# Second attention's rounds: the choice of experts woven into the older group's output on VectorE

### What is the reference?

```python
probs = softmax(concat([attn, sink_col]))             # second attention
out = probs[..., :t] @ v + probs[..., t:] * v_null
h = h + out
x = layernorm(h)
logits = x @ router_w.T + router_b                    # mixture of experts
probs = softmax(logits)
topk_p, topk_i = top_k(probs, 2)
gates = sum(onehot(topk_i) * topk_p[..., None], axis=1)
```

### What was edited?

In rounds 4 to 9 one function takes the place of `result(t - 2)` and `choose(t - 4)`. It holds the same operations on the same data; those of the two functions take turns, and `after(1)` or `after(2)` waits for all but the last one or two operations. It stands where `result` stood, so `units(t)` comes after both. `s_both` and then `s_r` are incremented at its end. Rounds 2, 3, 10 and 11 keep the old functions.

```diff
--- before.py
+++ after.py
@@ -1159,6 +1159,71 @@
                         after()
                         v.tensor_scalar(mv2[:, g, :, 1], mv2[:, g, :, 1], LN_EPS, None, ALU.add).then_inc(s_r, 1)
 
+                    def result_and_choice(n, q):
+                        g = n % 2
+                        rows = xr[:, q % RING, :, :]
+                        best, less = rows[:, :, C + 2], rows[:, :, C + 3]
+
+                        def out_row(s):
+                            hr = h[:, J * n + s, :]
+                            step(v.scalar_tensor_tensor(hr, bank[5][:, s * C:(s + 1) * C], rden1[:, s:s + 1], hr, ALU.mult, ALU.add))
+
+                        def row_stats(s):
+                            step(v.bn_stats(st2[:, s, :], h[:, J * n + s, :]))
+
+                        def row_moments(s):
+                            step(v.bn_aggr(mv2[:, g, s, :], st2[:, s, :]))
+
+                        dve.wait_ge(s_l, n + 1)
+                        step(v.tensor_tensor(den[:, :], rsum[:, g, :], esink[:, g, :], ALU.add))
+                        dve.wait_ge(s_ls, q + 1)
+                        step(v.scalar_tensor_tensor(wk[:, :, :], lg[:, :, :], 0.0, e_b, ALU.is_equal, ALU.mult))
+                        after(1)
+                        step(v.reciprocal(rden1[:, :], den[:, :]))
+                        after(1)
+                        step(v.tensor_reduce(red[:, :], wk[:, :, :], AX.X, ALU.min))
+                        dve.wait_ge(s_q, n + 1)
+                        dve.wait_ge(s_hx, n + 1)
+                        after(1)
+                        out_row(0)
+                        after(1)
+                        step(v.tensor_scalar(rows[:, :, C + 1], red[:, :], float(E), None, ALU.add))
+                        step(v.tensor_copy(rows[:, :, C], tok_id[:, SET * q:SET * q + SET]))
+                        step(v.tensor_tensor(hot2[:, 0, :, :], e_b, over(red[:, :]), ALU.is_equal))
+                        out_row(1)
+                        out_row(2)
+                        dve.wait_ge(s_le, q + 1)
+                        after(2)
+                        step(v.scalar_tensor_tensor(pm[:, :, :], hot2[:, 0, :, :], -2.0, pe_[:, :, :], ALU.mult, ALU.add))
+                        step(v.tensor_reduce(posf[:, 0, :], pe_[:, :, :], AX.X, ALU.add))
+                        out_row(3)
+                        after(2)
+                        step(v.tensor_reduce(red[:, :], pm[:, :, :], AX.X, ALU.max))
+                        after(2)
+                        step(v.reciprocal(best, posf[:, 0, :]))
+                        row_stats(0)
+                        after(2)
+                        step(v.tensor_tensor(wk[:, :, :], pm[:, :, :], over(red[:, :]), ALU.is_equal))
+                        after(2)
+                        step(v.scalar_tensor_tensor(less, red[:, :], 1.0, best, ALU.subtract, ALU.mult))
+                        row_stats(1)
+                        after(2)
+                        step(v.tensor_tensor(wk[:, :, :], wk[:, :, :], e_b, ALU.mult))
+                        row_stats(2)
+                        row_stats(3)
+                        after(2)
+                        step(v.tensor_reduce(red[:, :], wk[:, :, :], AX.X, ALU.min))
+                        row_moments(0)
+                        row_moments(1)
+                        after(2)
+                        step(v.tensor_tensor(hot2[:, 1, :, :], e_b, over(red[:, :]), ALU.is_equal))
+                        row_moments(2)
+                        row_moments(3)
+                        after(2)
+                        v.tensor_tensor(both[:, :, :], hot2[:, 0, :, :], hot2[:, 1, :, :], ALU.add).then_inc(s_both, 1)
+                        after()
+                        v.tensor_scalar(mv2[:, g, :, 1], mv2[:, g, :, 1], LN_EPS, None, ALU.add).then_inc(s_r, 1)
+
                     def row_offset(n):
                         g = n % 2
                         dve.wait_ge(s_s, n + 1)
@@ -1260,13 +1325,15 @@
                         if t < NG:
                             row_spread(t)
                             moments(t)
-                        if 2 <= t <= NG + 1:
+                        if t == 4:
+                            dve.wait_ge(s_ids, 16)
+                        if 4 <= t <= NG + 1:
+                            result_and_choice(t - 2, t - 4)
+                        elif 2 <= t <= NG + 1:
                             result(t - 2)
                         if t < NG:
                             units(t)
-                        if 4 <= t <= NG + 3:
-                            if t == 4:
-                                dve.wait_ge(s_ids, 16)
+                        if NG + 2 <= t <= NG + 3:
                             choose(t - 4)
                         if t in GATE_AT:
                             kind_gate(GATE_AT[t])
```

### What did one profiled run look like?

How to read it: one execution, slowest core, us unless ns; L and a number is a source line. 1 busy time by engine, 2 the same in 40 slices (tenths; PEclk the granted TensorE clock), 3 DMA queues, 4 the chain that set the end, 5 groups by cost and what they waited for, 6 DMA issues and landing times. The chain is left out here.

```text
span 670.5 us, 14058 instructions
## 1 busy us (share of the span) xinstructions
PE 492.4 (73%) x3870; PEld 403.9 (60%) x3871; DVE 404.8 (60%) x1592; ACT 360.0 (54%) x1002; POOL 271.6 (41%) x449
## 2 busy tenths in 40 slices
PE   5677894565675586687888796736599999999930
PEld 1655674234553445566676685622499999999920
DVE  5745454376998987984578789674233343343415
ACT  3154342697688977556767665410355556656510
POOL 2032160354434235341312767777044444454430
PEclk9578889777888757998988998755799999999975
DMA  8500000000000000006000011116477776777129
GB/s 239 156 1 2 2 2 2 1 0 0 1 1 2 0 0 2 1 1 253 4 1 1 33 37 42 45 50 200 160 186 194 192 203 189 186 201 193 57 74 302
DMA packets 44145, 53.98 MB, mean 81 GB/s; under 512 B 9950, under 2 KB 28643, under 8 KB 43836
## 3 DMA queue, kind: packets, MB, share of 16 engines
q1 hardware_dynamic: 37468, 42.69, 22.4%
q0 software_dynamic: 4608, 8.54, 3.7%
q10 hardware_dynamic: 2016, 2.13, 1.1%
HBM read 41.56 MB, written 12.81 MB: 81 GB/s over the span
## 5 line engine op out<-in xcount | busy, mean ns | idle before, releaser
L1518 POOL DMA_INDIRECT ys_rows<-yo,dest x80 | 78.6, 983 | 99.1 <-POOLq L1515 84.2
L1814 ACT ACTIVATE early_weights<-acc,work 128x128 f32<-128x128 f32 x320 | 86.9, 383 | 56.0 <-ACTq L1811 56.0
L2141 PE MATMUL acc<-w_all,early_weights 128*128 x640 | 85.0, 281 | 1.9 <-issue 0.8
L2130 PE MATMUL acc<-xT,work 128*128 128x128 f32 x640 | 80.2, 280 | 1.8 <-PEq L2126 1.8
L2141 PEld LDWEIGHTS acc<-w_all,early_weights 128*128 128x128 f32 x640 | 77.5, 191 | 6.1 <-issue 4.0
L1556 ACT ACTIVATE signs<-act,neg_t 128x512 bf16<-128x512 f32 (+1 forms) x108 | 68.9, 641 | 18.6 <-POOL neg_t L1416 12.4
L2130 PEld LDWEIGHTS acc<-xT,work 128*128 128x128 f32 x640 | 76.3, 195 | 3.2 <-issue 3.0
L716 POOL DMA_INDIRECT xs_rows<-xr,posi x64 | 63.0, 984 | 25.7 <-issue 17.0
L1344 DVE COPY xT<-acc 128x256 f32<-128x256 f32 x40 | 17.0, 424 | 71.1 <-DVEq L1343 71.1
L148 POOL TENSOR_TENSOR rstd<-mv,cst 128x3 f32<-128x3 f32 x8 | 6.9, 868 | 90.8 <-POOLq L147 88.4
L1859 PE MATMUL acc<-ident,kept 128*128 128x128 f32 x120 | 21.2, 340 | 25.1 <-DVEq L1063 15.5
(11 more groups left out here) (321 smaller groups left out, 1217.9 us busy)
## 6 DMA issues: line engine op xcount, KB each, us to landing
work<-in_w1b SPq DMA_DIRECT2D x74, 258.0 KB, 2.9
xg<-xs_rows SPq DMA_DIRECT2D x80, 66.0 KB, 2.1
w_all<-in_w SPq DMA_DIRECT2D x1, 4096.0 KB, 13.8
w_all<-ys_rows SPq DMA_DIRECT2D x16, 256.0 KB, 6.3
code_r<-in_ids SPq DMA_DIRECT2D x1, 2048.0 KB, 8.3
out<-h SPq DMA_DIRECT2D x16, 128.0 KB, 2.8
work<-in_w1b ACTq DMA_DIRECT2D x6, 258.0 KB
ys_rows<-yo,dest POOLq DMA_INDIRECT x80
```

The costliest lines, as they stand in the source:

```text
L1518: nc.gpsimd.indirect_dma_start(ys_dram[:, :], bass.IndirectOffsetOnAxis(dest[:, m, n:n + 1], 0), yo[:, m, n, :], None, bounds_check=TOPK * ...
L1814: m = nc.scalar.activation(hid[:, at, c, :], acc[:, at, c * P:(c + 1) * P], ACT.Gelu, bias=w1b[:, n, FF + c:FF + c + 1])
L2130: t = nc.tensor.matmul(acc[:, at, c * P:(c + 1) * P], w1b[:, n, c * P:(c + 1) * P], xT[:, at, :], start=True, stop=True)
L2141: t = nc.tensor.matmul(acc[:, at, 0:P], hid[:, at, c, :], w2_all[:, bass.ds(row // REGION, 1), c, :].rearrange("p a c -> p (a c)"), start= ...
```

### What were the times without the change?

| what | value |
|---|---|
| time, median of 3 runs | 667.48 us (667.34 to 667.92) |
| the profiled execution's own time | 673.35 us |
| its span | 670.5 us |
| VectorE busy | 404.8 us (60%) |
| TensorE busy | 492.4 us (73%) |
| ScalarE busy | 360.0 us (54%) |
| GpSimd busy | 271.6 us (41%) |

### What was predicted before the run?

The prediction took VectorE's work to bound the second attention's late rounds. It set 0.5 to 0.9 us carried into round 8 against 0.7 us lost at GpSimd's power, a sum near zero: 667.1 us, range 665.3 to 668.7 us.

### What happened to the run time?

New time over old: 0.9936, so faster.

The changed kernel takes 664.71 us (median of 19 runs); the kernel before, run beside it, 667.92 us (19 runs). The ratio is 0.9936, with a 95% interval from 0.9913 to 0.996: 2.7 to 5.8 us less. Two of the 19 runs of the changed kernel fell in a slower state; the ratio leaves them out, so it is not the quotient of the two medians (0.9952). The forecast was 667.1 us and most likely no change.

The account below looks back on a forecast made before the run.

Parts of the forecast that it names:

- The step that failed: Second attention, rounds before round 6: they wait for kind projections that the weave hardly moves, so little is gained there.
- carried into round 8: Saving of the rounds before round 8 that reaches it: 0.5 to 0.9 us.
- The size of the weave: VectorE's result and choice in late rounds: 4.7 us woven instead of 5.6, about 0.9 us saved a round.
- way to a faster end: Tighter weave, 1.5 us saved a round, about 665.3 us; faster by over 0.2% had chance 0.26.
- The later units: Units follow the choice, 2 us later within the round; ScalarE's normalization and TensorE's next states wait, round 7 perhaps too.
- the bound given: Round 6 gains 0.8 us at most, because the units come later.
- Rounds 8 and 9: Round 8's saving ends in a wait for scores; round 9's earlier choice meets a busy queue, GpSimd's power starts 1.3 us later.
- this loss: Round 9: the variance comes last and delays GpSimd's power by 1.3 us, standing still absorbs about 0.6: 0.7 us lost.

### Why was the prediction wrong?

The prediction was 667.1 us with no change likeliest; the measured ratio is 0.9936, 2.7 to 5.8 us less, and 664.71 us lies below its range.

**The main cause.** In rounds 4 to 7 of the second attention VectorE's woven stretch is shorter, and these four rounds take 62.2 us woven against 67.1 us unwoven, 4.9 us less; about 1 us of that is lost again by the last scatter. With the weave in these rounds alone the kernel takes 664.09 us (ratio 0.9932), as with the whole change; with the weave in rounds 8 and 9 alone it takes 668.19 us (ratio 0.9999). The same order without the weave is slower than before, ratio 1.013. With round 4 alone woven, the way from round 4's rotation to the last scatter is already 2.8 us shorter, of 3.9 us with the whole change.

Of the 4.9 us I estimate 1.7 for TensorE's clock: six projections take 2.84 us instead of 4.54, and VectorE waits for TensorE behind them in either kernel (2.43 and 3.62 us). The other 3.2 us are VectorE's shorter stretch, and they are not all the weave's: about 0.8 us is one operation of round 4's choice that takes 1.04 us where it meets an addition of GpSimd's and 0.22 us where the changed order takes it away from it. No run moved that addition alone, so this share is read from rows and not shown.

**The step that failed** is that the rounds before round 6 "wait for kind projections that the weave hardly moves", so that only 0.5 to 0.9 us would be carried into round 8. Rounds 4 and 5 alone became 1.50 and 1.98 us shorter. In round 4 nothing that VectorE waited for stood behind the choice, so a shorter choice shortened the round. TensorE did stand before the kind projections (six matmuls on `w_qkvg` at the end of round 4, on which round 5 waits), but part of what it waited for was the choice itself, 0.89 us, most of it, by the rows, the 0.8 us just named; without them it would have waited about 0.1 us, and whether the clock would then have held without the weave was not tried. After that wait the granted clock over the projections was 0.61 of full, most of them at the lower of its two levels, and they took 4.54 us; woven, there is no wait, the clock is 1.00, and they take 2.84 us. In the kernel before with only that wait filled by idle matmuls they also took 2.84 us. I counted a TensorE wait as slack, and its end and the speed behind it both hung on the choice. The Trainium skill, page "TensorE: Matmul & The Clock Gate", section "Part 1: The HAM clock gate (the "warmup" mystery)", says that "activity releases the throttle"; the trace agrees, with 0.61 after the wait and 1.00 with it filled.

**The size of the weave** was put at 4.7 us for result and choice, 0.9 us saved; it measured 4.13 us in round 7, 1.5 us saved. The forecast had named 1.5 us a round as its way to a faster end, at 665.3 us. Fewer operations of the woven order stall than I counted. The count of operations is the same. The Trainium skill, page "VectorE: DVE Perf Modes", section "The DRAIN you can't avoid", says that the next operation does not start until the pipe is empty, that one which is not held starts earlier, and that for eight copies a semaphore after each cost nothing extra; by the last alone the weave would save nothing. The trace does not agree with that for short operations: an operation of 0.23 us was followed after 0.14 us by one that does not read its result and after 0.26 us by one that does, and the same operations take 1.5 us less when dependent ones are set apart.

**The later units** (they come behind the choice now) were to make rounds 6 and 7 wait for TensorE's next states. The mechanism is real: in the order without the weave round 7 waits 1.66 us there and grows from 14.17 to 16.79 us. In the changed kernel the units begin 4.13 us after the result's first operation instead of 2.68, 1.45 us later and not 2, and that wait is 0.72 us in round 6, as before, and absent in round 7. What takes back part of the saving is another wait: the maxima now stand 0.92, 0.76 and 0.77 us for the scores in rounds 4, 6 and 7, and round 5's gate (`kind_gate`'s product, behind a ScalarE function) waits 0.78 us for ScalarE. So round 6 gained 0.83 us, which is the bound given, and round 7 0.59 where it was to begin waiting: together 1.42 us against 0.5 to 0.9 carried.

**Rounds 8 and 9** went as forecast in kind. Round 8's own saving ends in a wait for scores (2.67 us woven, 0.46 before). In round 9 the positions come about 1.8 us sooner after round 8's, GpSimd's power waits 0.80 us for the variance, not 1.3, and the way from round 8's rotation to the last scatter is 54.85 us woven against 54.60 before. I had put this loss at 0.7 us; it is 0.25. The earlier rounds cost round 8 about 0.7 us that I had not in the sum: with rounds 4 to 7 woven and 8 and 9 not, that way is 55.30 us. The transposes of the attention weights, which wait for ScalarE's exponentials, begin 0.23 us after round 8's rotation there, against 0.30 us ahead of it before. That this is all of the 0.7 us was not tried, and with the idle matmuls and nothing woven the same way took 54.02 us, so it moves by such amounts without the weave too.

**The sum** at the last scatter is 4.9 - 0.7 - 0.25 = 3.95 us, inside the measured 2.7 to 5.8 us. The traces of before and after differ by 10.4 us of span; 1.36 us of that lie ahead of round 4, 3.48 us behind the last scatter, and 1.66 us in a slow clock at the start of round 4 in the one trace of before.

### What carries over to other kernels?

When two dependent chains of short operations share an in-order engine, setting one between the other's steps shortens both at no extra work, but look at who hangs on the ends: the same order without the weave cost 1.3% here. A wait of TensorE that ends on the engine being sped up is not slack, and its price includes the clock of what runs behind it. Before adding up a change in a pipeline, follow the next releaser as well: here half of each late round's saving ended in a wait for scores that had not been in the trace.

### What had not been expected of the hardware

Eight idle 128 by 128 products, sixteen matmuls in the trace, took 2.03 us of TensorE's time, more than the 0.9 us gap that they filled, and made the six projections behind them 1.7 us faster (4.54 to 2.84 us).

A 128x64 operation of the choice in round 4 that takes 0.22 us in other rounds took 1.03 to 1.04 us in the three traces in which round 4's choice came behind the units (of before, with rounds 8 and 9 alone woven, and with the filled wait), and 0.22 us where it came ahead of them, woven or not. Each time a 128x384 addition of GpSimd's began 0.04 to 0.05 us ahead of it, and the operation ended 0.07 to 0.08 us after that addition. With the order alone the addition meets a later operation of the choice, which takes 0.75 us instead of 0.23. Timeline of the kernel with rounds 8 and 9 alone woven, then with the order alone:

```profile
352.21 1.00 POOL L1511 TENSOR_TENSOR hd<-hd,vnull_rows 128x384 f32<-128x384 f32 x1 [0.21 <-ACT xn L1681]
352.25 1.04 DVE L1255 TENSOR_TENSOR hot<-eidm,red 128x64 f32<-128x64 f32 x1
```

```profile
353.27 1.00 POOL L1512 TENSOR_TENSOR hd<-hd,vnull_rows 128x384 f32<-128x384 f32 x1 [0.21 <-ACT xn L1682]
353.39 0.17 DVE L1262 RECIPROCAL xr<-posf 128x4 f32<-128x4 f32 x1
...
353.59 0.75 DVE L1264 TENSOR_TENSOR wk<-pm,red 128x64 f32<-128x64 f32 x1
```

The slow operations read two tensors; the reciprocal, which reads one, runs under the same addition in its usual 0.17 us. In the changed kernel the addition falls into VectorE's wait for scores and the maxima (0.69 us as elsewhere). That the addition holds VectorE up is what these four traces suggest; no run moved it alone.

One kernel's time varied with TensorE's mean granted clock: among the runs of the changed kernel 660.02 us at 0.854 and 667.01 us at 0.834. A single pair of traces could not have settled a difference of 4 us; the lengths of the woven rounds, which repeat to 0.01 us, could.
